# The first unit's maxima found in two passes: near keys first, the other keys in strips of 256 columns

### Which function is being tuned?

```python
xn = _layernorm(x)                                   # after layer 0
q, k, v = split_heads(xn @ c_attn_w + c_attn_b)      # 16 heads of 8
# BLOCK = 64; each query sees its own block (causal) and every 4th key before it
w = einsum(q, concat(k_strided, k_block)) * scale + mask
w = softmax(w, axis=-1)                              # needs each row's maximum
attn = einsum(w, concat(v_strided, v_block)) @ c_proj_w + c_proj_b
y = real(ifft(fft(xn) @ w_freq)) + bias              # here: xn @ G, G made on the chip
x = x + attn + y
```

### Which lines change?

- New steps L00 and L01: scores of the first two tiles' queries against their own tiles' keys (near keys), for two heads each. L00 stands ahead of K02, L01 behind it. VectorE reduces each (128 rows, 512 values) into a tile of its own, and N of unit 0 takes the larger of both maxima. GpSimd gives out the first 256 low-part keys by an operation of their own so that L00 can start.
- Unit 0's four A steps keep the two strided key sets only: 256 columns per head where there were 384. Their matmuls have 256 columns each (before, 128).
- Two of the three value matmuls of V01 are steps Z00 and Z01 between the A steps, and Y00, the spectral map of tiles 0 to 2, moves from ahead of K02 to behind A10.
- Banks and the mask's columns are laid out for that, the second chunk's transposes go to another bank with two 384-column matmuls ahead of them, and the steps of units 0 to 2 are ordered anew.

```diff
-LEAD_MB = (6, 7, 4, 5, 6, 7, 4, 2, 5, 7, 7)
-AB = ((0, 1), (2, 3))
+LEAD_MB = (6, 7, 4, 5, 6, 4, 5, 6, 7, 5, 6, 7)
+AB = ((2, 3), (0, 1))
+NEAR_AT = ((0, 1), (2, 3))
...
-RAMP_STEPS = [("Y", 0, 0), ("K", 0, 2), ("K", 0, 3), ("G", 0, 2), ("G", 0, 3)]
+RAMP_STEPS = [("L", 0, 0), ("K", 0, 2), ("L", 0, 1), ("G", 0, 2), ("K", 0, 3), ("G", 0, 3)]
+DVE_RAMP = [("L", 0, 0), ("L", 0, 1), ("K", 0, 2)]
...
-    A00 A01 A02 A03 A10 V01 M00 A11 A12 S00 S01 A13 S02 S03 P00 S04 A20 S05 A21 M10 P01 P02 A22 S10 A23 S11 S12
-    W00 A30 S13 A31 S14 M20 P10 S15 A32 S20 A33 S21 S22 Y01 P11 P12 S23 A40 S24 A41 M30 S25 W10 A42 S30 S31 A43
+    A00 A01 Z00 A02 Z01 A03 V01 A10 Y00 M00 A11 S00 S01 A12 S02 S03 A13 P00 S04 S05 P01 M10 P02 S10 S11 A20 S12 A21 W00
+    S13 A22 S14 P10 A23 S15 A30 A31 M20 P11 A32 S20 A33 S21 S22 Y01 P12 S23 A40 S24 A41 M30 S25 W10 A42 S30 S31 A43
...
-    M00 V01 S00 S01 S02 S03 S04 S05 M10 O00 S10 S11 S12 S13 S14 M20 S15 S20 S21 S22 O10 S23 S24 M30 S25 S30 S31
+    M00 V01 S00 S01 S02 S03 S04 S05 M10 S10 O00 S11 S12 S13 S14 S15 M20 S20 S21 S22 O10 S23 S24 M30 S25 S30 S31
     S32 O20 S33 S34 M40 S35 S40 S41 S42 S43 O30 M50 S44 S45 S50 S51 S52 O40 S53 S54 M60 S55 S60 S61 S62 M70 O50
...
-    A00 A01 A02 A03 N00 A10 A11 A12 A13 N10 A20 A21 A22 A23 N20 W00 A30 A31 A32 A33 N30 Y01 A40 A41 W10 A42 A43
+    A00 A01 A02 A03 N00 A10 A11 Y00 A12 A13 N10 A20 W00 A21 A22 A23 N20 A30 A31 A32 A33 N30 Y01 A40 A41 W10 A42 A43
...
@@ -826,10 +828,14 @@
                     pool.wait_ge(m_used[wk.misc()], wk.of_bank() + 1)
                     both, high = whole(wk, hi - lo), high_part(i, hi - lo)
                     if side == "K":
+                        G_.tensor_tensor(k0[:, 0:PW], both[:, 0:PW], high[:, 0:PW].bitcast(F32),
+                                         ALU.subtract).then_inc(k_near, 1)
                         at = every(lo, hi)
                         G_.tensor_tensor(k0[:, strided(lo, hi)], both[:, at], high[:, at].bitcast(F32), ALU.subtract)
-                    G_.tensor_tensor((q0 if side == "Q" else k0)[:, lo:hi], both, high.bitcast(F32),
-                                     ALU.subtract).then_inc(qk_ready, 1)
+                        G_.tensor_tensor(k0[:, PW:hi], both[:, PW:], high[:, PW:].bitcast(F32),
+                                         ALU.subtract).then_inc(qk_ready, 1)
+                    else:
+                        G_.tensor_tensor(q0[:, lo:hi], both, high.bitcast(F32), ALU.subtract).then_inc(qk_ready, 1)
                 elif kind == "G":
...
                     if n < STRIPS:
-                        V.tensor_reduce(best, banks[:, lo:lo + 2, 0:KW], AX.X, ALU.max).then_inc(a_used, 1)
+                        V.tensor_reduce(best, banks[:, lo:lo + 2, 0:PW], AX.X, ALU.max).then_inc(a_used, 1)
                     else:
                         scores = banks[:, lo:lo + 2, :].rearrange("p b n -> p (b n)")[:, 0:3 * PW]
                         V.tensor_reduce(best, scores.rearrange("p (k r n) -> p r k n", k=3, r=2),
                                         AX.XY, ALU.max).then_inc(a_used, 1)
+                elif kind == "L":
+                    dve.wait_ge(near_ps, i + 1)
+                    b0, b1 = NEAR_AT[i]
+                    V.tensor_reduce(near_mx[:, :, 2 * i:2 * i + 2].rearrange("p t m -> p m t"),
+                                    banks[:, b0:b1 + 1, 0:PW].rearrange("p m (t n) -> p m t n", t=2),
+                                    AX.X, ALU.max).then_inc(near_used, 1)
                 elif kind == "N":
                     top4 = mx[:, g % 2, :, :]
                     hi, lo = nm[:, g % 2, :, :, 0], nm[:, g % 2, :, :, 1]
                     dve.wait_ge(a_used, 4 * (g + 1))
+                    if g == 0:
+                        dve.wait_ge(near_used, 2)
+                        V.tensor_tensor(top4, top4, near_mx[:, :, :], ALU.max).then_inc(near_in, 1)
+                        dve.wait_ge(near_in, 1)
                     V.tensor_scalar(hi, top4, -1.0, None, ALU.mult).then_inc(n_hi, 1)
                     dve.wait_ge(n_hi, g + 1)
                     V.scalar_tensor_tensor(out=lo, in0=top4, scalar=-1.0, in1=hi.bitcast(F32),
...
-            wk.run(layer1, RAMP_STEPS + DVE_STEPS)
+            wk.run(layer1, DVE_RAMP + DVE_STEPS)
...
             def transposes2(c):
+                if c:
+                    busy(2, 0)
                 pe.wait_ge(xn2_ready, c + 1)
                 if c == 0:
                     pe.wait_ge(r_act, 4)
+                else:
+                    pe.wait_ge(m_used[X2B[1]], 1)
                 for t in range(*CHUNKS[c]):
                     last = pe.transpose(bank[X2B[c]][:, sub(c, t)], xn2[:, t, :], ident)
...
+                    if (kind, i) == ("G", 3):
+                        pe.wait_ge(xn2T_ready, 2)
...
-                    rows = rows[0:3] if i == 0 else [rows[3], xn2T[:, ST - 1:OWN:ST], xn2T[:, OWN:TOK]]
-                    for k, row in enumerate(rows):
-                        last = mm(o[:, tiles[k]], row, w1["wv"])
+                    if i:
+                        last = mm(o[:, tiles[2]], xn2T[:, OWN:TOK], w1["wv"])
+                    else:
+                        for k, row in enumerate(rows[0:3]):
+                            last = mm(o[:, tiles[k]], row, w1["wv"])
                     last.then_inc(m_ps, 1)
                     values.append((m_used[wk.misc()], wk.of_bank() + 1))
+                elif kind == "L":
+                    if i == 0:
+                        pe.wait_ge(mask_ready, 1)
+                        pe.wait_ge(identr_ready, 1)
+                        pe.wait_ge(g_sb, 2)
+                        for b in NEAR_AT[0] + NEAR_AT[1]:
+                            mm(bank[b][:, 0:PW].rearrange("p (t n) -> p t n", t=2), identr[:, :], maskr[:, :, 2 * NG:KW],
+                               True, False, skip_group_check=True)
+                        pe.wait_ge(qk_ready, 1)
+                        pe.wait_ge(k_near, 1)
+                    for t in range(2):
+                        for m in range(2):
+                            rows = slice(32 * (2 * i + m), 32 * (2 * i + m) + 32)
+                            last = mm(bank[NEAR_AT[i][m]][:, tiles[t]], q0[rows, tiles[t]], k0[rows, tiles[t]], False, t == 1,
+                                      skip_group_check=True)
+                    last.then_inc(near_ps, 1)
+                elif kind == "Z":
+                    at, before = FILLS[FILL_OF["V", 0, 1]]
+                    if i == 0:
+                        pe.wait_ge(m_used[at], before)
+                        pe.wait_ge(xn2T_ready, 2)
+                    mm(bank[at][:, tiles[i]], xn2T[:, (tiles[3], slice(ST - 1, OWN, ST))[i]], w1["wv"])
                 elif kind == "A":
                     n, tile = 4 * g + i, 2 * p + i // 2
                     if n >= 2:
                         pe.wait_ge(a_used, n - 1)
-                    if n == 1:
-                        pe.wait_ge(m_used[AB[1][0]], FILLS_OF[AB[1][0]])
-                        pe.wait_ge(xn2T_ready, 2)
+                    if n == 0:
+                        pe.wait_ge(near_used, 2)
                     if n < STRIPS:
-                        busy(BESIDE[n], AB[n % 2][0])
-                        if n == 0:
-                            pe.wait_ge(mask_ready, 1)
-                            pe.wait_ge(identr_ready, 1)
                         for m in range(2):
-                            mm(bank[AB[n % 2][m]][:, 0:KW], identr[:, :], maskr[:, tile, :], True, False,
+                            mm(bank[AB[n % 2][m]][:, 0:PW], identr[:, :], maskr[:, tile, 0:PW], True, False,
                                skip_group_check=True)
                         if n == 0:
                             pe.wait_ge(qk_ready, 2)
                             pe.wait_ge(k0_ready, 2)
-                        for k, keys in enumerate((slice(TOK, KC), slice(OWN, TOK), tiles[tile])):
-                            for m in range(2):
-                                r = 2 * (i % 2) + m
-                                rows = slice(32 * r, 32 * r + 32)
-                                last = mm(bank[AB[n % 2][m]][:, k * P:(k + 1) * P], q0[rows, tiles[tile]],
-                                          k0[rows, keys], False, k == 2, skip_group_check=True)
+                        for m in range(2):
+                            r = 2 * (i % 2) + m
+                            rows = slice(32 * r, 32 * r + 32)
+                            last = mm(bank[AB[n % 2][m]][:, 0:PW], q0[rows, tiles[tile]], k0[rows, OWN:KC], False, True,
+                                      skip_group_check=True)
                         last.then_inc(a_ps, 1)
```

More of the change, by code:

```diff
@@ L37 @@
 LN2_AT = 5
-X2B = (6, 3)
+X2B = (6, 7)
 SCALE = float(np.float32(1) / np.sqrt(np.float32(HD)))
@@ L53 @@
 STRIPS = 4
-BESIDE = (0, 0, 0, 0)
 PARTS = ("local", "own", "other")
@@ L159 @@
 FILL_OF = {step: n for n, step in enumerate(s for s in ALL_STEPS if s[0] in MISC)}
```

(17 more changed lines are left out.)

### What did one profiled run look like?

How to read it: one execution, slowest core, us unless ns; L and a number is a source line. 1 busy time by engine, 2 the same in 40 slices (tenths; PEclk the granted TensorE clock), 3 DMA queues, 4 the chain that set the end, 5 groups by cost and what they waited for, 6 DMA issues and landing times.

```text
span 132.3 us, 2883 instructions; the slowest of 8 cores (129.9 to 132.3 us)
## 1 busy us (share of the span) xinstructions
PE 125.1 (95%) x1023; PEld 108.2 (82%) x1023; DVE 91.1 (69%) x241; ACT 86.2 (65%) x182; POOL 40.1 (30%) x71
## 2 busy tenths in 40 slices
PE   5987999999999999999999899999999998999982
PEld 4754999899999999999999767778877877787731
DVE  0486999898565668788766689959868786781122
ACT  4116695895432577772678895866887868689830
POOL 4233245458267878400005792000030000000000
PEclk9999999888889999999999999999999999999999
DMA  3899998000000009985670147686400000000002
GB/s 60 211 277 329 278 335 290 4 0 2 0 0 5 0 23 306 285 191 143 159 203 28 45 139 177 163 177 162 117 15 5 0 0 5 0 0 0 5 0 79
DMA packets 7247, 13.95 MB, mean 105 GB/s; under 512 B 1354, under 2 KB 3250, under 8 KB 7106
## 3 DMA queue, kind: packets, MB, share of 16 engines
q1 hardware_dynamic: 6930, 13.66, 37.6%
q10 hardware_dynamic: 304, 0.12, 0.5%
HBM read 7.35 MB, written 1.74 MB: 69 GB/s over the span
## 4 chain that ended last, share of the span: by engine, by line
PE 79%; DVE 8%; DMA 4%; issue 2%; POOL 1%; ACT 1%; SPq 1%; DVEq 0%; ACTq 0%
PE banks L1158 76%; DMA x_tok<-x_dram 4%; DVE mx L1093 2%; POOL ln L710 1%; DVE stats L887 1%; ACT experts L538 1%; DVE mx L1090 1%; PE banks L1393 1%; PE banks L1254 1%; PE banks L1386 1%; DVE moments L866 1%; DVE x_tok L990 0%; DVE xn L882 0%; DVE actT L1005 0%; DVE x_tok L1134 0%
## 5 line engine op out<-in xcount | busy, mean ns | idle before, releaser
L538 ACT ACTIVATE experts<-banks 128x512 f32<-128x512 f32 x48 | 27.1, 600 | 6.8 <-PE banks L1158 5.8
L1093 DVE TENSOR_REDUCE mx<-banks 128x2 f32<-128x768 f32 x28 | 25.8, 952 | 6.7 <-PE banks L1158 6.5
L617 ACT ACTIVATE sil<-banks,pack 128x384 f32<-128x384 f32 (+1 forms) x32 | 16.8, 528 | 19.6 <-PE banks L1158 19.5
L1158 PE MATMUL banks<-xh,W1s 128*128 128x384 f32 (+1 forms) x128 | 26.3, 328 | 0.3 <-DVE actT L1005 0.2
L1005 DVE SCALAR_TENSOR_TENSOR actT<-banks,pack,sil 128x384 f32<-128x384 f32 (+1 forms) x32 | 17.3, 548 | 7.2 <-ACT sil L617 6.8
L1158 PE MATMUL banks<-experts,actT 128*128 128x128 f32 x160 | 21.4, 283 | 0.0
L1158 PEld LDWEIGHTS banks<-xh,W1s 128*128 128x128 f32 x128 | 20.2, 196 | 1.2 <-ACT xh L488 0.5
L1158 PEld LDWEIGHTS banks<-experts,actT 128*128 128x128 f32 x160 | 20.3, 199 | 0.0
L1158 PE MATMUL banks<-xl,W1s 128*128 128x384 f32 (+1 forms) x64 | 15.0, 317 | 0.1
L990 DVE SCALAR_TENSOR_TENSOR x_tok<-banks,w,x_tok 128x128 f32<-128x128 f32 x40 | 11.8, 345 | 4.5 <-PE banks L1158 3.6
L714 POOL TENSOR_TENSOR W1s<-experts,W1s 128x512 fp32r<-128x512 f32 x7 | 9.1, 1303 | 13.3 <-ACT W1s L480 11.6
(11 more groups left out here) (217 smaller groups left out, 202.4 us busy)
## 6 DMA issues: line engine op xcount, KB each, us to landing
experts<-experts_dram SPq DMA_DIRECT2D x7, 384.0 KB, 11.3
qp<-qp SPq DMA_DIRECT2D x1, 1792.0 KB, 8.5
W1s<-kz SPq DMA_DIRECT2D x2, 624.0 KB
pack<-pack_dram SPq DMA_DIRECT2D x1, 1028.0 KB, 15.1
W1s<-kz SPq DMA_DIRECT2D x2, 432.0 KB
W1s<-k_held SPq DMA_DIRECT2D x4, 144.0 KB
pack<-pack_dram SPq DMA_DIRECT2D x1, 544.0 KB, 8.5
W1s<-kz SPq DMA_DIRECT2D x2, 192.0 KB
```

Source lines behind the costliest of these rows:

```text
L538: S.activation(pT[:, n % 8, :], bank[score_bank(n)[0]], ACT.Exp).then_inc(p_ready, 1)
L617: S.activation(sil[:, u % 2, 0:n], bank[2 * (u % 2)][:, 0:n], ACT.Silu, bias=b1[:, j, e:e + 1]).then_inc(sil_ready, 1)
L1093: V.tensor_reduce(best, scores.rearrange("p (k r n) -> p r k n", k=3, r=2), AX.XY, ALU.max).then_inc(a_used, 1)
L1158: return pe.matmul(o, l, r_, start=first, stop=last, **k)
```

### What were the times without the change?

| what | value |
|---|---|
| time, median of 3 | 133.04 us (132.74 to 134.74) |
| the profiled execution | 134.08 us, span 132.3 us |
| spans of the eight cores | 129.9 to 132.3 us |
| TensorE busy | 125.1 us, 95% of the span |
| VectorE busy | 91.1 us, 69% |
| ScalarE busy | 86.2 us, 65% |
| chain that ended last | TensorE 79%, VectorE 8%, DMA 4% |

### Did it help?

New time over old: 1.0147, so slower.

The changed kernel took 134.8 us, median of 4 runs (134.41 to 135.49), against 132.97 us before (132.74 to 134.74). The ratio is 1.0147, with a 95% interval of 1.0113 to 1.0182: slower by 1.5%, outside the forecast range of 131.2 to 133.6 us.

The account below looks back on a forecast made before the run. VectorE was taken to set the pace up to unit 0's maxima: 1.3 us saved less 0.4 and 0.2 leaves 0.7 to 0.8, of which 0.6 to 0.7 reaches the end, giving 132.4 us, range 131.2 to 133.6.

Parts of the forecast that it names:

- Step 1: Unit 0's four strips on VectorE behind the last keys: 2.66 us in place of 3.98, so 1.3 us less.
- The two terms against it: On VectorE in unit 0: second near reduction holding up K02's drain, 0.4 us; combining of maxima with its wait, 0.2 us.
- Step 2: Unit 0's first maxima come 0.7 to 0.8 us earlier; TensorE can follow, values and Y00 filling its waits between strips.
- Step 3: Behind unit 0: the order of units 1 and 2 decides whether TensorE keeps its lead; given no size of its own.
- Step 4: Strongest way to slower: late ScalarE key and query copies, Y00 and unit 1's later strips delaying M10 0.5-1 us; 133.7 us.

### Why was the prediction wrong?

The kernel became slower because the change also sets anew the order of the steps behind the first unit's maxima, and the prediction gave that order no price. With the new ramp kept and the old order put back on all three engines, the kernel took 133.23 us, ratio 0.9997 (0.9974 to 1.0021) to the kernel before; with the old ramp and the new order alone it took 134.64 us, ratio 1.0123. The change as a whole took 134.8 us, ratio 1.0147.

The new order left VectorE idle for 2.94 us and then with four reductions in a row, for which TensorE and ScalarE waited. With the four A steps of unit 2 and the first two of unit 3 back in their old places, 0.9 of the 1.75 us lost up to the end of the span came back.

**Step 1, VectorE's work behind the last keys shrinks by 1.3 us: nearly the right size, but not the saving it stood for.** A strip of 512 values took 0.69 to 0.72 us where 0.66 was estimated, the four 2.82 in place of 3.98 us, which is 1.16 less. The two terms against it held as well: the strips began 0.43 us later behind the transposes (0.4 was forecast for the second near reduction), and the combining of the maxima cost 0.20 (0.2). What the sum lacked is that VectorE waits more between the strips, 0.80 us in all where it was 0.16.

**Step 2, 0.7 to 0.8 us earlier first maxima: wrong.** They came at 8.46 us behind the second chunk's transposes, 0.1 later than before: the 1.16 us were used up by the 0.43 and 0.20 and by 0.64 us of more waiting. The failed assumption was that VectorE alone sets the pace and that TensorE can follow. In the kernel before TensorE needed as long for a strip as VectorE did. TensorE's timeline of the kernel before, a strip being the mask's matmuls and the scores behind them:

```profile
76.18 0.57 PE L1158 MATMUL banks<-maskr,identr 128*128 128x384 f32 x2
76.69 0.55 PE L1158 MATMUL banks<-k,q 32*128 32x128 f32 x6
77.17 0.62 PE L1158 MATMUL banks<-maskr,identr 128*128 128x384 f32 x2
77.72 0.55 PE L1158 MATMUL banks<-k,q 32*128 32x128 f32 x6
```

From the second strip's mask to its scores are 0.55 us, from the first strip's scores to the next mask 0.48: 1.03 us of TensorE's time for a strip whose reduction takes VectorE 0.99. Four such strips, A10 (0.46) and the values (1.08) are 5.66 of the 5.80 us from the first mask to the first maxima; TensorE had 0.14 us to give. The new strips cost it 0.74 us each, 1.16 less in all. But the near pass ahead of them puts in mask matmuls of 0.71 us and twice 0.37 us of scores, 1.45 together, and so costs TensorE 0.3 us more than the narrow strips save. The forecast took it that the total of matmul columns hardly changes. So it is, 6144 in four strips of 1536 before, and 6144 in four of 1024 and a near pass of 2048 after; but the columns taken away saved 1.16 us and as many put in cost 1.45. The forecast let the values and Y00 fill waits between the strips. TensorE's timelines of both kernels show no idle time from the transposes to the first maxima, and in the changed kernel it is VectorE that waits, 0.28 and 0.52 us ahead of the third and the fourth strip. With the old order behind the first maxima, and the values and Y00 taken out from between the strips, the first maxima came at 8.04 us: TensorE was then idle for 1.00 us ahead of them, and VectorE's reductions, the combining and the negations bind. So the two engines are nearly in step. For the kernel before this is read from the rows alone; no run there changed one engine's work and left the other's.

**Step 3, "the order of units 1 and 2 decides whether TensorE keeps the lead": named, but not costed.** It decided the sign. Four A steps of unit 2 moved behind unit 1's first score steps. VectorE, which waited 0.95 us at that point in the kernel before, waited 2.94, and then had unit 2's four reductions to do one after the other while TensorE (0.25 us) and ScalarE (1.00 us) waited for their result: the third unit's maxima are turned at 21.16 us instead of 18.64. VectorE's first reduction of unit 2, in the kernel before and in the changed one:

```profile
86.97 1.82 DVE L1093 TENSOR_REDUCE mx<-banks 128x2 f32<-128x768 f32 x2 [0.95 <-PE banks L1158]
...
89.04 0.96 DVE L1099 TENSOR_REDUCE mx<-banks 128x2 f32<-128x768 f32 x1 [2.94 <-PE banks L1174]
```

Counted by the distance from the transposes to the end, 1.75 us in all, putting the parts back one after the other gives:

| part put back | end of span | gained |
|---|---|---|
| none, the changed kernel | 60.31 | |
| unit 2's four A steps among unit 1's S steps, VectorE's list to match | 59.78 | 0.53 |
| and unit 3's first two A steps ahead of the S steps | 59.41 | 0.37 |
| and the order of A12, A13, P and M, and ScalarE's order | 58.65 | 0.76 |
| and the ramp: the kernel before | 58.56 | 0.09 |

The gains belong to this sequence of steps and are not prices of the parts by themselves. With A20 and A21 alone moved back on TensorE the end came at 60.70, 0.39 us later than in the changed kernel, because VectorE's next step was another one: it waited 3.17 us. With A20 and A21 back and P01 still ahead of M10, the second unit's maxima came at 14.73 us, 14.02 in the changed kernel.

The last 0.76 us was not split by a run. The traces of the two kernels on its sides show 6.27 and 5.26 us from the first to the second unit's maxima. Of that 1.0 us, 0.57 is P01, moved ahead of them from behind. Of the other 0.44, 0.25 us shows as idle time: with only A11 left between M00 and S00, TensorE waits until ScalarE has the first maxima copied, and A12 is no longer there to fill it. The rest is not placed.

**Step 4, the way to the other side: right in direction, its causes mostly not.** It was priced at 133.7 us, by late copies of the first keys and queries on ScalarE and by a late M10. The copies were not late: the first maxima's copy found ScalarE idle for 1.08 us, 1.31 before. M10 did come late, by 0.36 us. But Y00, one of the two causes named for it, was not one that shows: with the old order put back and Y00 left where the change has it, M10 came at 13.72 us, against 13.66 in the kernel before and 14.02 in the changed one. And the larger loss lay behind M10. The forecast had no term for waits that an order makes behind M10, and so both this price and the range ended too low.

The busy share of TensorE hides all of this. Two windows of the changed kernel (stretch, its length, busy time of TensorE's matmuls, of its weight loads, of VectorE, ScalarE and GpSimd, granted clock, DMA share, GB/s):

```profile
86.00:90.00 4.00, 3.84 (x36) 2.54 (x32) 1.06 (x3) 3.22 (x7) 0.00 (x0) 1.00 0.53 124
90.00:94.00 4.00, 3.75 (x36) 2.45 (x38) 3.90 (x8) 1.94 (x5) 0.00 (x0) 1.00 0.62 151
```

The same two stretches, counted from the transposes, of the kernel with the new ramp and the old order:

```profile
87.17:91.17 4.00, 3.88 (x37) 2.80 (x36) 3.53 (x5) 2.95 (x6) 0.00 (x0) 1.00 0.52 131
91.17:95.17 4.00, 4.00 (x41) 3.35 (x41) 3.45 (x8) 3.23 (x6) 0.00 (x0) 1.00 0.56 131
```

TensorE's matmuls are busy for 3.84 and 3.75 of 4 us against 3.88 and 4.00, a difference of 0.29 us in 8. Its weight loads are busy for 4.99 us against 6.15, a fifth less, and VectorE for 4.96 against 6.98. The Trainium skill, "Trainium Kernel Development and Optimization", section "Performance Expectations", calls matmul busy time a bad metric for how close a kernel is to its limit, because matmuls are pipelined, and the busy share of weight loads a good one. These windows agree.

### What carries over to other kernels?

When two engines pass work to each other at nearly the same rate, making one's share cheaper gives at most the small difference between them, here 0.14 us where 0.7 was forecast; put the two rates side by side before taking the saving as time. In a hand-ordered schedule the order is a change of its own: see for every engine which of its steps is next when its present one ends, and what that step waits for, since a hole on an engine with 69% of busy time can cost more than a saving in work brings. And a step moved on one engine's list wants its neighbours on the other lists moved with it; moved alone, it left VectorE a hole of 3.17 us where there had been one of 2.94.

### What did the runs show of the hardware?

TensorE's clock fell around a short rest, and also with hardly any. In the run with the value and spectral matmuls put behind the first maxima (135.62 us, against 133.23 with them between the strips), TensorE was idle for 0.62 to 1.02 us ahead of those maxima on the eight cores. The granted clock fell from 1.00 to 0.50 on all of them, and the values and Y00 took 1.46 to 1.61 and 1.41 to 1.49 us where they take 1.07 and 0.83 at the full clock. On six cores it fell during the idle time or up to 0.3 us behind it. On the other two it fell 0.4 and 1.0 us before TensorE was idle, while strips and A10 ran; so the rest is not what it hangs on everywhere. In the kernel before the same happened on three of eight cores, where the only idle time shown near it is 0.33 or 0.34 us, ahead of the transposes. Windows of one of them, whose strips begin at 73.50 us:

```profile
76.00:78.00 2.00, 2.00 (x17) 1.40 (x15) 1.59 (x3) 1.90 (x7) 1.56 (x4) 0.85 0.56 139
78.00:80.00 2.00, 2.00 (x9) 1.83 (x10) 1.93 (x4) 0.29 (x1) 0.06 (x1) 0.50 0.68 163
```

The clock is at 0.50 in the second stretch, although TensorE is busy by the record for all of both; it had been passing strips to VectorE, nearly in step with it. Whether that is what lowers the clock no run shows. Those three cores had their first maxima 0.4 to 0.6 us later than the others, and an end about 0.5 us later. The Trainium skill, "TensorE: Matmul & The Clock Gate", section "What's actually happening", puts the granted clock at two values, 1.2 and 2.4 GHz, set by how busy TensorE has been. The windows agree on the two values, with 1.00 and 0.50 and values between them only where a window holds both; the busy time of the records, 2.00 of 2.00 us, does not foretell the fall. Neither the changed kernel nor the one with the new order alone had a core with such a fall there, so the clock is no part of why they were slower.
